# Where each later image's folded matrix is split, and which engine evacuates z

### What is the reference?

```python
# block 1 (weights g, theta, phi with 64 rows; out with 128 rows)
pairwise = theta_x @ phi_x / N          # theta_x: (N, 64), phi_x: (64, N)
z = x + out_w @ (pairwise @ g_x).T + out_b      # = x + A x + d, A from phi_x @ g_x (64 x 64)
# block 2
scores = theta2(z).T @ phi2(z) / sqrt(128)      # 1024 x 1024
out = z + conv1(z @ softmax(scores, axis=-1).T)
```

### What does the change do?

For every later image the matrix is evacuated once, by VectorE, which adds the identity on the way (`AT`), and GpSimd then makes `AT_hi` and `AT_lo` from it in SBUF; PE's job Z waits for `a_lo`. PE's identity product stays for image 0 alone. `make_Z` of images 2 and 3 moves from VectorE to ScalarE, as image 1 had it.

```diff
-SPLIT_ORDER = [... if job in ("t0", "t1") or (b and job in ("A", "V0", "V1", "V2"))]
+SPLIT_ORDER = [... if job in ("t0", "t1") or (b and job in ("V0", "V1", "V2"))]
...
             def job_A(b):
                 pe.wait_ge(aux_free, aux_before(b, "A"))
-                in_matrix = b < 2
-                nc.tensor.matmul(aux[:, 0:C], wi[:, I_T:I_T + C], R[:, :], start=True, stop=not in_matrix)
-                if in_matrix:
+                nc.tensor.matmul(aux[:, 0:C], wi[:, I_T:I_T + C], R[:, :], start=True, stop=b > 0)
+                if b == 0:
                     nc.tensor.matmul(aux[:, 0:C], identity[:, :], identity[:, :], start=False, stop=True)
...
             def job_Z(b, half):
                 pe.wait_ge(x_lo, (b - 1) * HALVES + half + 1)
+                pe.wait_ge(a_lo, b)
...
-            def high_A(b):                                  # ScalarE
-                act.wait_ge(aux_ready, aux_after(b, "A"))
-                nc.scalar.activation(AT_hi[:, :], aux[:, 0:C], ACT.Copy).then_inc(aux_high, 1)
             def make_Z(b, half):
+                if b >= Z_BUFFERS:
+                    act.wait_ge(result_ready, (b - Z_BUFFERS + 1) * GROUPS)
...
-                if t == 2:
-                    high_A(b)
-                if t == 3 and b == 1:
+                if t == 3:
                     make_Z(b, 1)
...
-                if t == 2 and b == 1:
+                if t == 2:
                     make_Z(b, 0)
...
-            def low_A(b):                                   # VectorE
-                dve.wait_ge(aux_high, high_after(b, "A"))
+            def make_A(b):
+                dve.wait_ge(aux_ready, aux_after(b, "A"))
+                if b > 1:
+                    dve.wait_ge(a_lo, b - 1)
                 nc.vector.tensor_tensor(d[:, :], aux[:, C:C + 1], bias[:, B_O:B_O + 1], ALU.add)
-                nc.vector.tensor_tensor(AT_lo[:, :], aux[:, 0:C], AT_hi[:, :].bitcast(F32),
-                                        ALU.subtract).then_inc(aux_free, 1)
-            def make_Z(b, half):
...
-                nc.vector.scalar_tensor_tensor(out=Z[:, b % Z_BUFFERS, columns(half)], in0=aux[:, :],
-                                               scalar=d[:, :], in1=X[:, b % 2, columns(half)],
-                                               op0=ALU.add, op1=ALU.add).then_inc(aux_free, 1)
+                nc.vector.tensor_tensor(AT[:, :], aux[:, 0:C], identity[:, :], ALU.add).then_inc(aux_free, 1)
...
                 if t == 2:
-                    low_A(b)
-                if t == 3 and b > 1:
-                    make_Z(b, 1)
+                    make_A(b)
...
-                if t == 2 and b > 1:
-                    make_Z(b, 0)
...
+            def split_a(b):                                 # GpSimd
+                pool.wait_ge(aux_free, aux_after(b, "A"))
+                nc.gpsimd.tensor_copy(AT_hi[:, :], AT[:, :]).then_inc(a_hi, 1)
+                pool.wait_ge(a_hi, b)
+                nc.gpsimd.tensor_tensor(AT_lo[:, :], AT[:, :], AT_hi[:, :].bitcast(F32),
+                                        ALU.subtract).then_inc(a_lo, 1)
...
                     if t == 1 and i:
                         low_x(i + 1, 1)
+                    if t == 2:
+                        split_a(i + 1)
                     if n < len(V_PARTS):
                         split_first_values(n)
                     if t == 2:
```

More of the change, by code:

```diff
@@ L59 @@
              + [(b, job) for b in range(2, IMAGES) for job in JOBS])
-SPLIT_ORDER = [(b, job) for b, job in AUX_ORDER if job in ("t0", "t1") or (b and job in ("A", "V0", "V1", "V2"))]
+SPLIT_ORDER = [(b, job) for b, job in AUX_ORDER if job in ("t0", "t1") or (b and job in ("V0", "V1", "V2"))]
 def aux_before(b, job):
@@ L147, in build @@
         first_a, x_hi, x_lo = sem("first_a"), sem("x_hi"), sem("x_lo")
+        a_hi, a_lo = sem("a_hi"), sem("a_lo")
         first_z, first_z_hi, first_z_lo = sem("first_z"), sem("first_z_hi"), sem("first_z_lo")
@@ L677, in make_pg @@
                 copy_pg(aux[:, :], half, aux_free)
-            def low_A(b):
-                dve.wait_ge(aux_high, high_after(b, "A"))
+            def make_A(b):
+                dve.wait_ge(aux_ready, aux_after(b, "A"))
+                if b > 1:
+                    dve.wait_ge(a_lo, b - 1)
                 nc.vector.tensor_tensor(d[:, :], aux[:, C:C + 1], bias[:, B_O:B_O + 1], ALU.add)
-                nc.vector.tensor_tensor(AT_lo[:, :], aux[:, 0:C], AT_hi[:, :].bitcast(F32),
-                                        ALU.subtract).then_inc(aux_free, 1)
-            def make_Z(b, half):
[L686 to L689, removed]
-                nc.vector.scalar_tensor_tensor(out=Z[:, b % Z_BUFFERS, columns(half)], in0=aux[:, :],
-                                               scalar=d[:, :], in1=X[:, b % 2, columns(half)],
-                                               op0=ALU.add, op1=ALU.add).then_inc(aux_free, 1)
+                nc.vector.tensor_tensor(AT[:, :], aux[:, 0:C], identity[:, :], ALU.add).then_inc(aux_free, 1)
             def low_t(b, half):
```

### What does the profiler show before the change?

How to read it: one execution, slowest core, us unless ns; L and a number is a source line. 1 busy time by engine, 2 the same in 40 slices (tenths; PEclk the granted TensorE clock), 3 DMA queues, 4 the chain that set the end, 5 groups by cost and what they waited for, 6 DMA issues and landing times.

```text
span 167.1 us, 2601 instructions
## 1 busy us (share of the span) xinstructions
PE 161.3 (97%) x965; PEld 135.0 (81%) x965; DVE 128.6 (77%) x217; ACT 93.8 (56%) x178; POOL 68.2 (41%) x79
## 2 busy tenths in 40 slices
PE   7998999899999999999999999999999999999994
PEld 6875787687888887888788887888788888888893
DVE  1334797999888877788888887588889888888612
ACT  3034477678557546537566655447576666665710
POOL 1016685287102295262425287251525252830420
DMA  4602221000000010000000110000000101000111
GB/s 138 208 0 53 77 64 62 0 4 2 2 0 0 4 63 0 0 0 4 0 0 22 43 65 1 0 0 0 0 6 2 63 3 64 0 0 0 63 67 63
DMA packets 2829, 4.76 MB, mean 29 GB/s; under 512 B 448, under 2 KB 1280, under 8 KB 2816
## 3 DMA queue, kind: packets, MB, share of 16 engines
q1 hardware_dynamic: 2304, 4.39, 7.6%
q10 hardware_dynamic: 512, 0.20, 0.6%
HBM read 2.49 MB, written 2.10 MB: 27 GB/s over the span
## 4 chain that ended last, share of the span: by engine, by line
PE 87%; DVE 9%; ACT 2%; issue 1%; POOL 0%; ACTq 0%; DVEq 0%; POOLq 0%
PE numer L347 23%; PE turned L327 15%; PE ring L231 9%; PE ring L233 8%; PE ring L232 8%; PE aux L293 4%; DVE negmax L720 3%; PE aux L354 3%; PE aux L243 2%; PE aux L237 2%; DVE P L728 2%; PE aux L360 2%; PE ring L237 2%; PE aux L231 2%; PE aux L233 2%; PE aux L232 2%
## 5 line engine op out<-in xcount | busy, mean ns | idle before, releaser
L877 POOL TENSOR_SCALAR shift<-negmax,rho 128x1 f32<-128x1 f32 x32 | 26.8, 838 | 72.0 <-DVE negmax L720 69.9
L720 DVE TENSOR_REDUCE negmax<-ring 128x1 f32<-128x1024 f32 x32 | 39.1, 1223 | 14.5 <-PE ring L233 14.0
L552 ACT ACTIVATE PT_hi<-turned 128x512 fp32r<-128x512 f32 x62 | 33.6, 596 | 14.9 <-PE turned L327 14.8
L544 ACT ACTIVATE P<-ring,shift 128x1024 f32<-128x1024 f32 x32 | 35.8, 1118 | 10.9 <-POOL shift L877 10.7
L735 DVE TENSOR_TENSOR PT_lo<-turned,PT_hi 128x512 fp32r<-128x512 f32 x62 | 39.6, 680 | 0.6 <-ACT PT_hi L552 0.4
L327 PE MATMUL turned<-identity,P 128*128 128x128 f32 x256 | 33.4, 273 | 0.0
L327 PEld LDWEIGHTS turned<-identity,P 128*128 128x128 f32 x256 | 29.6, 141 | 3.1
L231 PE MATMUL ring<-Z_hi,t_hi 128*128 128x512 f32 x64 | 26.7, 417 | 0.4 <-ACT P L544 0.3
L728 DVE TENSOR_SCALAR P<-P,rden 128x1024 f32<-128x1024 f32 x32 | 25.4, 792 | 1.1
L233 PE MATMUL ring<-Z_lo,t_hi 128*128 128x512 f32 x64 | 25.2, 394 | 0.0
L232 PE MATMUL ring<-Z_hi,t_lo 128*128 128x512 f32 x64 | 25.2, 393 | 0.0
(11 more groups left out here) (119 smaller groups left out, 202.4 us busy)
## 6 DMA issues: line engine op xcount, KB each, us to landing
out_dram<-result SPq DMA_DIRECT2D x7, 256.0 KB, 2.0
X<-x_dram SPq DMA_DIRECT2D x3, 512.0 KB, 4.3
X<-x_dram SPq DMA_DIRECT2D x2, 256.0 KB, 3.9
out_dram<-result SPq DMA_DIRECT2D x1, 192.0 KB, 1.9
w<-weights_dram SPq DMA_DIRECT2D x1, 128.0 KB, 5.2
wi<-inner_dram ACTq DMA_DIRECT2D x1, 64.2 KB, 5.4
pg_w<-pg_weights_dram ACTq DMA_DIRECT2D x1, 64.0 KB, 3.4
pg_b<-pg_bias_dram ACTq DMA_DIRECT2D x1, 64.0 KB, 5.0
```

Of the source, the lines that this page charges most:

```text
L544: nc.scalar.activation(P[:, n % P_BUFFERS, :], ring[:, n % 2, :], ACT.Exp, bias=shift[:, t:t + 1], accum_out=den[:, t:t + 1]).then_inc(pro ...
L552: nc.scalar.activation(PT_hi[:, group % GROUPS, half_chunks(half), k * TILE:(k + 1) * TILE], turned[:, columns(half)].rearrange("p (j r) - ...
L720: nc.vector.tensor_reduce(negmax[:, t:t + 1], ring[:, n % 2, :], AX.X, ALU.max, negate=True).then_inc(max_ready, 1)
L877: nc.gpsimd.tensor_scalar(shift[:, t:t + 1], negmax[:, t:t + 1], rho[:, b % 2, t:t + 1], rho[:, b % 2, t:t + 1], ALU.subtract, ALU.add).th ...
```

### How fast was the old version?

| | before |
|---|---|
| timed runs, median (lowest to highest) | 169.13 us (168.91 to 169.25) |
| span of the profiled execution, first to last instruction | 167.1 us |
| mean granted TensorE clock, share of full | 1.000 |
| PE busy | 161.3 us, 97% |
| PEld busy | 135.0 us, 81% |
| DVE busy | 128.6 us, 77% |
| ACT busy | 93.8 us, 56% |
| POOL busy | 68.2 us, 41% |
| chain that ended last | PE 87%, DVE 9%, ACT 2% |

### Did it help?

New time over old: 1.0264, so slower.

The changed kernel takes 173.52 us (173.43 to 173.64) against 169.08 us: 1.0264 times as long, with a 95% interval of 1.0247 to 1.0281. That is 4.4 us slower, and above the predicted range. The 169.08 us are the median of four runs (168.91, 169.04, 169.13 and 169.25); the 169.13 us given ahead of the prediction are the median of three of them.

A forecast was written before the change was run, and what follows sets the result against it. TensorE was taken to bound the kernel; 1.1 + 0.9 + 0.9 = 2.9 us for images 1, 2 and 3, less about 0.3 us for small waits, on 169.13 us gave 171.7 us, between 170.5 and 172.4.

The forecast's parts named there:

- TensorE sets the end, so an added wait counts in full: At Z0: TensorE, busy 97% of the span, runs in order, so a wait there holds back all that follows.
- Images 2 and 3 lose 0.9 us each: Before Z0 of images 2 and 3: GpSimd's two operations and two hand-offs make the remainder ready some 0.9 us later.
- Image 1 loses 1.1 us: At image 1's existing 0.74 us wait: GpSimd's split, begun 0.21 us late behind a shift, adds 1.1 us.
- Small waits behind it give back about 0.3 us: Behind the added wait: a later TensorE no longer meets some small waits, so about 0.3 us comes off.
- The identity product of image 1, which is no longer needed, gives nothing back: In TensorE's work before image 1's wait: the dropped product ends before that wait, so it saves nothing.
- VectorE's four additions aren't what TensorE waits for: On VectorE: losing four additions of 0.75 us each does not shorten what TensorE waits for.
- ScalarE has room: On ScalarE: at 56% busy, it has the room.
- the strongest way to the other side: VectorE's loop sets the pace in tiles 2 and 3: 3.0 us come back, about 168.7 us; chance of faster 0.05.

### Why was the prediction right in direction and too small in size?

The kernel became 4.4 us slower (173.52 against 169.08 us) because the matrix that TensorE needs for z was made ready later: by VectorE, then by two operations in a row on GpSimd (the rounded part, then the remainder), where before ScalarE and VectorE had split it straight from PSUM. TensorE waits for it, and what stands behind z in its program waits too. For image 1 that wait grew from 0.74 to 2.14 us, and TensorE's clock fell behind it. With the old split for image 1 alone the kernel took 170.67 us; with z moved to ScalarE alone, and the old split for all images, 169.44 us.

**TensorE sets the end, so an added wait counts in full.** Right. The delay that TensorE picked up at each image's z stayed to the end: it was 2.85 us behind at image 2's matrix, 3.8 us at image 3's and 4.8 us at the last tile, and the span grew by 4.7 us.

**Images 2 and 3 lose 0.9 us each, since the split ends that much later.** Right: 0.91 and 0.92 us by the starts of the matrix and of z (3.76 - 2.85 and 4.73 - 3.81). Rounding took 0.29 us and the remainder 0.46 us, as in the only earlier split of that size, and each of the two hand-offs 0.08 us.

**Image 1 loses 1.1 us: the same split, begun 0.2 us late behind the shift that GpSimd is making for a tile.** This is the step that failed: image 1 cost 2.9 us. Two things were missing in that term.

First, the remainder's 0.46 us was taken from a row in which VectorE wasn't scaling beside it. Here it ran beside VectorE's scaling of 128x1024 from SBUF to SBUF, and took 0.78 us (the scaling 0.89 us, against 0.75 us at the same place for image 2). With the scaling held until the remainder was written, the remainder took 0.45 us. The kernel before had a row that told of it: GpSimd's subtraction of 128x256 took 1.06 us beside the same scaling, and 0.74 us in the changed kernel, where it came after it. The shift cost less than the 0.2 us counted for it: the rounding began 0.15 us after the matrix was ready, against 0.08 us for image 2. In all z started 1.45 us later than before, not 1.1. The Trainium skill, page "SBUF — State Buffer", section "Who interferes with whom", says that a VectorE `tensor_scalar` in a two-port mode and GpSimd exclude each other. The traces agree in that the remainder and the scaling both took longer where they overlapped (0.78 against 0.45 us and 0.89 against 0.75 us). Whether one stands still for the whole of the other they leave open: the remainder ended 0.32 us after the scaling (34.41 and 34.09), which is less than the 0.46 us that it needs alone, and the rounding took its usual 0.29 us beside the same scaling.

Second, the prediction priced a wait as lost time only; its sum had no term for the clock. After the 2.14 us without work TensorE's granted clock was 0.54 of full on average from 34.5 to 38.2 us (0.50, the lower of its two levels, from 35 to 38 us), and products of 512 columns came 0.43 us apart instead of 0.23. From image 1's first half of z to its second took 3.72 us instead of 2.19, 1.5 us more. With 20 idle products put into the wait, which left z no earlier start, the clock stayed at 1.00, the two halves were 2.21 us apart, and the kernel took 172.18 us instead of 173.52, which is inside the range forecast. So the clock is the larger of the two omissions. The Trainium skill, page "TensorE: Matmul & The Clock Gate", section "Part 1: The HAM clock gate", says that the array runs at half its clock when it has been idle and at the full one when it has been busy. The granted clock of the changed kernel agrees in both directions: down after the wait, and back at 1.00 from 38.2 us on.

**Small waits behind it give back about 0.3 us, since a later TensorE no longer meets them.** Too much: 0.1 us came back between image 1 and image 2 (2.96 to 2.85 us behind), nothing after.

**The identity product of image 1, which is no longer needed, gives nothing back.** Right: the transposes behind it started at 31.25 us, against 31.27 us before, so nothing of its 0.22 us reached the wait.

**VectorE's four additions aren't what TensorE waits for, and ScalarE has room.** Right, and so the strongest way to the other side, in which VectorE sets the pace and its 3.0 us come back in full, didn't come about. VectorE's busy time fell by 2.9 us, and its idle time before the row maxima rose from 14.0 to 21.9 us. With z on ScalarE alone the kernel was 0.4 us slower, about the price of the two identity products that this needs.

With image 1 at 2.9 us instead of 1.1, the sum is 2.9 + 0.9 + 0.9 = 4.7 us, which is the difference of the two spans (171.8 and 167.1 us); the medians of the timed runs differ by 4.4 us.

### What carries over to other kernels?

Moving work from a busy engine to an idle one can help only if the busy engine is what the pacing engine waits for; count the operations and hand-offs between a producer and that engine, since a chain one engine longer is paid at each pass (0.9 us for each of images 2 and 3 here). Take a duration from a row with the same neighbours on the other engines: GpSimd's 128x128 subtraction took 0.46 us, or 0.78 us when VectorE scaled rows beside it. And where TensorE already waits, a longer wait can cost twice, once as time and once as a lower clock behind it; filling it with idle products shows which of the two it is, and in this kernel got 1.3 us back.

### What did the runs show of the hardware that was not expected?

One wait was enough to bring the clock down, and not in every execution. It stayed full after a wait of 0.74 us for the same operand in the kernel before, and after the waits of 0.76 us for images 2 and 3. All four executions of the changed kernel, whose trace has the wait of 2.14 us, lost it (mean granted clock 0.989 or 0.990). With VectorE's scaling held until the remainder was written, where the wait is 1.81 us in the one trace, two executions of the same kernel lost it (173.02 and 173.09 us) and two kept it (172.29 and 171.69 us), so that its time goes by the clock. In the traced one of the first pair the products slowed down only from 35.39 us on, 1.26 us after TensorE had gone back to work at 34.13: the rows that are slow need not be the first behind the wait that made them so.
